# A new head, an own order for iterations 0 to 7 and products of cleared tiles on TensorE in a fused attention and feed-forward kernel

### What is the reference?

```python
# x (8, 1024, 256), 16 heads of 64; layernorm over the last axis
def attn(x):
    bias = rel_table[clip(s - t + 16, 0, 32)]            # per head
    q, k, v = (einsum('btc,hcd->bhtd', x, W) for W in (Wq, Wk, Wv))
    scores = q @ k.T / 8 + bias                          # causal mask
    return softmax(scores) @ v @ Wp + bp
def ffn(x):
    xr, xk = mix(x, x_prev, mu_r), mix(x, x_prev, mu_k)
    return sigmoid(xr @ W_r.T) * (relu(xk @ W_k.T) ** 2 @ W_v.T)
x = x + layernorm(attn(layernorm(x)))
x = x + layernorm(ffn(layernorm(x)))
```

### What does the change do?

The head is written out by itself in place of iterations -2 and -1. The weights of q and k are loaded ahead of the tokens, and those of v behind them. The maxima over partitions are found by a transpose, a reduction, a diagonal and a product with ones on TensorE and VectorE; no `partition_all_reduce` is left. ScalarE normalises the first tokens and scales the bands. The parts of the weights that only later pairs want are scaled and split on ScalarE and GpSimd instead of VectorE. The projections of the head and its nine fills use more PSUM banks than before, and the v projections come after the first tile of scores. The scales of Wp and of the feed-forward weights are found together in iteration 1, and these weights are split by ScalarE in iterations 3 and 4 and by GpSimd in 4 and 5. Iterations 0 to 7 have an order of their own (`early`) on every engine, which takes one PSUM bank or the other for a projection in another sequence. In the head TensorE also makes 38 products of a cleared 128x128 with a cleared 128x512 tile (`keep_busy`), whose results nobody reads. Iterations 8 to 63 and the closing part keep their order.

```diff
-SCALES_READY, WP_SCALES_READY, FFN_SCALES_READY = 5, 11, 22
+QK_READY, V_READY, LATE_READY = 4, 8, 25
+LATE = 1
...
+START = [("q0", -2, 2), ("k0", -2, 3), ("q1", -2, 4), ("k1", -2, 5), ("q0", -1, 0), ("q1", -1, 1), ("k0", -1, 0),
+         ("k1", -1, 1), ("v0", -2, 0), ("v1", -2, 1), ("v0", -1, 0), ("v1", -1, 1)]
+START_ORDER, QK_ORDER = ("q0", "k0", "q1", "k1"), ("q0", "q1", "k0", "k1")
...
+        banks = [misc[0][:], misc[1][:], score_ps[1][:, 0], score_ps[1][:, 1], score_ps[0][:, 0], score_ps[0][:, 1]]
+        top_ps = max_ps[:, 0]
+        head_ps = [misc[0][:], misc[1][:], max_ps[:, 1], score_ps[0][:, 1]]
...
+            load_weights(0)
+            load_weights(1)
+            for half in range(2):
+                rows = slice(half * HALF, (half + 1) * HALF)
+                sp.dma_start(x0[:, rows], x_rows[rows].rearrange("g p c -> p g c")).then_inc(x0_in[half], 16)
...
+            load_weights(2)
+            load_head(NB)
+            held(band_out, 32)
...
+            load_shift(-1, 1, 1, 0)
+            load_head(NB + 1)
+            transpose_head(-2)
+            load_values(-1, 1)
...
+            def turn_tops(case, src, scratch):
+                count = src.shape[1]
+                pe.wait_ge(top_ready, case + 1)
+                pe.transpose(scratch[0:count, 0:P], src, ident[:]).then_inc(top_spread, 1)
+            def spread_tops(case, count, scratch):
+                pe.wait_ge(top_spread, 4 * case + 3)
+                pe.matmul(scratch[:, P:P + count], ones[0:count, :], top_diag[0:count, 0:count], start=True,
+                          stop=True).then_inc(top_spread, 1)
...
+            def first_fill(f):
+                if f == 0:
+                    pe.wait_ge(ones_ready, 3)
+                    pe.wait_ge(band_scaled, 1)
+                    pe.wait_ge(proj_hi, 4)
+                elif f < 3:
+                    pe.wait_ge(proj_lo, 4)
+                elif f < 6:
+                    pe.wait_ge(fill_used, f - 2)
+                elif f == 8:
+                    pe.wait_ge(vec_setup, V_READY - 3)
+                else:
+                    pe.wait_ge(fill_used, f - 1)
+                fill_tile(fill_ps[f], f, -1)
...
+            def keep_busy(count):
+                for _ in range(count):
+                    pe.matmul(score_ps[1][:, 0], shift_all[0][:, 0:P], shift_all[0][:, 0:512], start=True, stop=True)
+            pe.wait_ge(ident_ready, 2)
+            pe.wait_ge(cleared, 4)
+            keep_busy(16)
+            turn_tops(0, top[:, 0:2], top_ps)
+            spread_tops(0, 2, top_ps)
+            keep_busy(14)
+            for g in range(5):
                 transpose_heads(g)
+                if g < 4:
+                    keep_busy(2)
+            project_qk("q0", -2, 0, 0)
+            transpose_heads(5)
+            transpose_heads(6)
+            project_qk("k0", -2, 0, 0)
+            transpose_heads(7)
+            project_qk("q1", -2, 0, 0)
+            project_qk("k1", -2, 0, 0)
             pe.wait_ge(cleared, 6)
...
+            first_fill(0)
+            first_fill(1)
+            first_fill(2)
+            project_qk("q0", -1, P, 0)
+            first_fill(3)
+            transpose_maxima(0, -1)
+            first_fill(4)
+            project_qk("q1", -1, P, 0)
+            first_fill(5)
+            pe.wait_ge(shift_ready[0], 1)
+            turn_tops(1, top[:, 2:3], top_ps)
+            first_fill(6)
+            spread_tops(1, 1, top_ps)
+            project_qk("k0", -1, P, 0)
+            first_fill(7)
+            project_qk("k1", -1, P, 0)
+            first_fill(8)
+            score(-1, 1, 1, 0, -1)
+            transpose_maxima(1, -1)
+            project_v("v0", -2, 0, 0, 0)
+            project_v("v1", -2, 2, 0, 0)
+            project_v("v0", -1, 4, 0, 0)
+            project_v("v1", -1, 6, 0, 0)
+            def early(n):
+                m, par, at, has = n // 2, n % 2, n % NPAIR, parts_of(n)
+                pair = (at + LEAD) % NPAIR
+                ring = (n + LEAD) // NPAIR % 2 * T
+                if has["prev"]:
+                    weigh_values(2, m, par, 1)
+                if has["next"]:
+                    fill(m, par, 0, at)
+                if has["att"]:
+                    score(m, par, 0, 1, at)
+                if n == LATE:
+                    late_turn(n)
+                    late_spread(n)
+                if has["prev"]:
+                    weigh_values(3, m, par, 1)
+                if has["qkv"]:
+                    project_qk("q0", n, pair * P, ring)
+                if has["att"]:
+                    score(m, par, 0, 2, at)
+                    score(m, par, 0, 3, at)
+                if has["next"]:
+                    fill(m, par, 1, at)
+                if has["qkv"]:
+                    project_qk("q1", n, pair * P, ring)
+                if has["next"]:
+                    fill(m, par, 2, at)
+                if has["att"]:
+                    score(m, par, 0, 4, at)
+                    score(m, par, 0, 5, at)
+                if has["next"]:
+                    fill(m, par, 3, at)
+                if has["att"]:
+                    weigh_values(0, m, par, 0)
+                if has["qkv"]:
+                    project_v("v0", n, 4 * par, pair // 2 * 2 * P, ring)
+                if has["next"]:
+                    transpose_maxima(0, n)
+                if has["att"]:
+                    score(m, par, 0, 6, at)
+                if has["next"]:
+                    fill(m, par, 4, at)
+                if has["qkv"]:
+                    project_qk("k0", n, pair * P, ring)
+                if has["next"]:
+                    fill(m, par, 5, at)
+                if has["att"]:
+                    score(m, par, 0, 7, at)
+                    score(m, par, 0, 8, at)
+                if has["next"]:
+                    fill(m, par, 6, at)
+                if has["qkv"]:
+                    project_v("v1", n, 4 * par + 2, pair // 2 * 2 * P, ring)
+                if has["att"]:
+                    score(m, par, 0, 9, at)
+                if has["next"]:
+                    fill(m, par, 7, at)
+                if has["att"]:
+                    weigh_values(1, m, par, 0)
+                    score(m, par, 0, 10, at)
+                if has["next"]:
+                    fill(m, par, 8, at)
+                if has["qkv"]:
+                    project_qk("k1", n, pair * P, ring)
+                if has["att"]:
+                    score(m, par, 0, 11, at)
+                if has["next"]:
+                    transpose_maxima(1, n)
+                    score(m, par, 1, 0, at)
...
+            def split_late():
+                act.wait_ge(vec_setup, LATE_READY)
+                for k in range(2):
+                    act.wait_ge(split_lo, W_SPLITS)
+                    nc.scalar.activation(wp_f32[k], wp_f32[k], ACT.Copy, scale=wp_scale[:]).then_inc(rest_scaled, 1)
+                    act.wait_ge(rest_scaled, 2 + k + 1)
+                    nc.scalar.copy(wp_split[:, 0, 4 * k:4 * k + 4, :], wp_f32[k]).then_inc(split_hi, 1)
+            def split_ffn():
                 for i in range(3):
...
+                    nc.scalar.activation(ffn_f32[:, i], ffn_f32[:, i], ACT.Copy, scale=ffn_scale[:, i:i + 1]
+                                         ).then_inc(rest_scaled, 1)
+                    act.wait_ge(rest_scaled, 2 + 2 + i + 1)
+                    nc.scalar.copy(ffn_split[:, 0, i], ffn_f32[:, i]).then_inc(split_hi, 1)
...
+            def first_norm(g):
+                act.wait_ge(x0_root, 12 * (g // HALF + 1))
+                act.wait_ge(x0_in[g // HALF], 16)
+                nc.scalar.activation(x0[:, g, :], x0[:, g, :], ACT.Identity, bias=bias0[:, g:g + 1],
+                                     scale=r0[:, g:g + 1]).then_inc(x0_ready, 1)
...
+            def split_values():
+                act.wait_ge(vec_setup, V_READY)
+                act.wait_ge(weights_in[2], 16)
+                nc.scalar.activation(w_f32[:, 2], w_f32[:, 2], ACT.Copy, scale=w_scale[:, 2:3]).then_inc(rest_scaled, 1)
+                act.wait_ge(rest_scaled, 2)
+                nc.scalar.copy(w_split[:, 0, 2, :, 0:FIRST], w_f32[:, 2, :, 0:FIRST]).then_inc(split_hi, 1)
+            def split_rest(i):
+                rest = w_f32[:, i, :, FIRST:H * D]
+                if i == 1:
+                    nc.scalar.activation(rest, rest, ACT.Copy, scale=w_scale[:, 1:2]).then_inc(rest_scaled, 1)
+                    act.wait_ge(rest_scaled, 1)
+                elif i == 0:
+                    act.wait_ge(q_scaled, 1)
+                nc.scalar.copy(w_split[:, 0, i, :, FIRST:H * D], rest).then_inc(split_hi, 1)
...
+            def row_tops(case, count, scratch):
+                dve.wait_ge(top_spread, 4 * case + 1)
+                dve.tensor_reduce(top_row[0:count, :], scratch[0:count, 0:P], AX.X, ALU.max).then_inc(top_spread, 1)
+            def diag_tops(case, count):
+                dve.wait_ge(top_spread, 4 * case + 2)
```

(260 more changed lines are left out.)

1367 lines of the change are left out of this document (737 added, 630 removed).

### What does the profiler show before the change?

The page is one execution under the profiler, slowest core; times in us unless marked ns, Lnnn a source line. Parts: engine busy times, 40 slices in busy tenths (PEclk is TensorE's granted clock), DMA queues, the critical chain, the costliest instruction groups (busy, mean ns, idle before and its releaser), DMA issues. The chain is left out here.

```text
span 2204.5 us, 76383 instructions
## 1 busy us (share of the span) xinstructions
PE 2068.1 (94%) x29904; PEld 1390.0 (63%) x29904; DVE 1947.6 (88%) x5227; ACT 1757.1 (80%) x2644; POOL 1798.8 (82%) x1485
## 2 busy tenths in 40 slices
PE   2797999999999999999999999999999999999976
PEld 1354566666666666666667666666666666666655
DVE  8786878999999999999999999999999998898857
ACT  2577888888888888888888888888888888888844
POOL 4367767889898998898889889988888898888862
PEclk8898999999999999999999999999999999999988
DMA  7111212233223222322322333222322322221251
GB/s 177 35 45 30 50 36 71 60 74 79 62 60 68 70 65 72 79 72 53 74 62 67 69 79 76 58 64 62 73 67 75 79 55 58 56 66 55 67 125 41
DMA packets 337606, 147.99 MB, mean 67 GB/s; under 512 B 173024, under 2 KB 336480, under 8 KB 337248
## 3 DMA queue, kind: packets, MB, share of 16 engines
q1 hardware_dynamic: 337248, 143.11, 26.6%
HBM read 25.04 MB, written 43.06 MB: 31 GB/s over the span
## 5 line engine op out<-in xcount | busy, mean ns | idle before, releaser
L1837 POOL TENSOR_TENSOR probs<-probs_f,probs 128x1024 f16<-128x1024 f32 (+3 forms) x704 | 1116.4, 1601 | 185.5 <-ACT probs L1040 178.1
L1020 ACT ACTIVATE probs_f<-score_ps,score_unit 128x1024 f32<-128x1024 f32 (+3 forms) x704 | 619.9, 881 | 278.9 <-DVE score_ps L1361 125.3
L1343 DVE TENSOR_REDUCE row_max<-max_ps 128x2 f32<-128x1024 f32 (+2 forms) x640 | 629.6, 1001 | 11.0 <-PE max_ps L719 10.9
L1040 ACT CAST probs<-probs_f 128x1024 f16<-128x1024 f32 (+3 forms) x704 | 573.3, 814 | 18.4
L753 PE MATMUL misc<-v_pair,probs 128*128 128x65 f16 x4608 | 440.4, 194 | 1.7 <-issue 1.7
L754 PE MATMUL misc<-v_pair,probs 128*128 128x64 f16 x4608 | 439.2, 193 | 0.0
L755 PE MATMUL misc<-v_pair,probs 128*128 128x65 f16 x4608 | 438.4, 193 | 0.0
L753 PEld LDWEIGHTS misc<-v_pair,probs 128*128 128x128 f16 x4608 | 418.0, 97 | 28.0 <-issue 22.2
L754 PEld LDWEIGHTS misc<-v_pair,probs 128*128 128x128 f16 x4608 | 419.2, 98 | 0.9
L755 PEld LDWEIGHTS misc<-v_pair,probs 128*128 128x128 f16 x4608 | 419.2, 98 | 0.0
L640 PE MATMUL misc<-xT,w_split 128*128 128x512 f16 x1536 | 368.2, 383 | 21.0 <-DVE q_lo L1302 17.1
(11 more groups left out here) (201 smaller groups left out, 3827.3 us busy)
## 6 DMA issues: line engine op xcount, KB each, us to landing
v_pair<-v_calc SPq DMA_DIRECT2D x64, 516.0 KB, 3.9
o_scratch<-o_stage SPq DMA_DIRECT2D x128, 256.0 KB, 3.2
xh<-x SPq DMA_DIRECT2D x56, 128.0 KB, 3.2
x_res<-x SPq DMA_DIRECT2D x56, 128.0 KB, 2.6
out<-tail SPq DMA_DIRECT2D x56, 128.0 KB, 1.7
shift_all<-shift_row SPq DMA_DIRECT2D x256, 1.0 KB
probs<-wqkv SPq DMA_DIRECT2D x1, 3072.0 KB, 12.8
probs<-band_scratch SPq DMA_DIRECT2D x8, 144.0 KB, 6.4
```

What stands on the lines that cost most here:

```text
L1020: nc.scalar.activation(dst, score_ps[t % 2][:, :, 0:width], ACT.Exp, scale=score_unit[:]).then_inc(exp_done, 1)
L1040: nc.scalar.copy(dst, src).then_inc(hi_done, 1)
L1343: last = dve.tensor_reduce(dst[:, :, i % 4:i % 4 + 1], max_ps[:, :, col:col + width], AX.X, ALU.max)
L1837: pool.tensor_tensor(low, copy_of(par + ahead, t)[:, 0:2 * width], high, ALU.subtract).then_inc(lo_done_pool, 1)
```

### What were the times without the change?

| quantity | value |
|---|---|
| median of 3 runs (range) | 2209.36 us (2208.81 to 2209.72) |
| profiled execution, its span | 2206.79 us, 2204.5 us |
| mean granted TensorE clock | 0.98 |
| busy: TensorE, VectorE, ScalarE, GpSimd | 94%, 88%, 80%, 82% |
| TensorE matmuls busy before 10 us, and from 40 to 50 us | 0 us, 0 us |
| granted clock from 40 to 50, 80 to 100, 160 to 180 us | 0.50, 0.74, 0.73 |
| first `partition_all_reduce` (GpSimd) | starts at 25.59 us |
| first tile of scores starts | 81.34 us |

### Did it help?

New time over old: 0.9772, so faster.

The changed kernel takes 2159.03 us (median of 4 runs, 2157.61 to 2161.04) against 2209.54 us beside it: ratio 0.9772, 95% interval 0.9755 to 0.9789, some 50 us saved.

A forecast was written before the change was run, and what follows sets the result against it. TensorE was taken to bound the kernel from iteration 8 on, so gains must come from the first 337 us: 2209.4 - 28 (head) - 24 (iterations 0 to 7) = 2157 us, 8 times in 10 between 2138 and 2180.

The forecast's parts named there:

- The head, forecast 28 us: Before iteration 0: its start moves from 83 to near 55 us, 28 us saved after giving 3 us back.
- VectorE's block of weight splits would go from the path: Head: the change takes VectorE's three 128x1536 weight splits, some 20 us, from ahead of the work TensorE needs.
- its excess (19.54 against some 6.2 us) lay beside GpSimd's scaling: Head: the splits' time beyond 6.2 us of 19.54 us lies beside GpSimd's 8.83 us band scaling.
- the v projections would leave the path: Head: the change takes the v projections from the path to iteration 0; no separate size given.
- Iterations 0 to 7, forecast 24 us: Iterations 0 to 7: 24 us saved of 254 us, from the reduction's hole and the new order.
- The reduction's 11.6 us: Iteration 2: the hole around the reduction over partitions, with ScalarE idle for 11.58 us, goes as a whole.
- "a good half" of 20 us: Iterations 0 to 7: the new order finds a good half of the about 20 us left besides the reduction's hole.
- The idle time, which the forecast took as the thing to win: Iterations 0 to 7: TensorE is busy for 222.46 us of 254 us, so 32 us are idle.
- the slow clock, which it named without a price: Iterations 0 to 7: at a granted clock of 0.93, some TensorE busy time is slow clock; no size given.
- Iterations 8 to 63 unchanged: From iteration 8 on: order unchanged, TensorE bound at 1781 us for 56 iterations, so no gain there.
- The products of cleared tiles cost nothing: Cleared-tile products on TensorE: they fill waits, hold the clock up and cost about nothing.
- The way to the other side: Early iterations each 4 us longer (32 us), only 20 us of the head saved: 2221 us; slower given 0.02.

### Why was the prediction right?

Predicted were 2157 us, between 2138 and 2180, and 0.96 for faster; measured were 2159.03 us, 0.9772 of the time before. The two sources that the forecast named, the head and iterations 0 to 7, gave the gain. Of its terms the new order was sized too low, a loss in iteration 0 was not in it, and the head came out 2.4 us short. These nearly cancel, so that the time was met within 2 us is in part luck.

**The main cause.** All of the gain that is the change's lies ahead of iteration 8: 46.0 us at a fixed point of that iteration (VectorE's maximum of its second fill, called its mark here). What the medians have beyond that, 50 us in all, is within the scatter of the unchanged stretch behind it (1855.8 and 1858.9 us in two executions of the changed kernel). The gain has three parts, and a loss of some 10 us in iteration 0 against them:

1. A shorter head, 25.6 us at the first fill of iteration 0 (58.35 us for 83.90 us). The largest piece that a run took apart was contention between VectorE and GpSimd. Three 128x1536 splits took 19.54 us on VectorE while GpSimd scaled the bands; with these two scalings alone moved to ScalarE they took 5.28 us, the first tile of scores came 11.2 us earlier, and the kernel before took 2195.46 for 2211.63 us (12 to 22 us by the interval). The Trainium skill's page "SBUF — State Buffer", section "SBUF: two separate sides", says that VectorE and GpSimd share a pair of ports under an exclusive lock held for a whole instruction, under which a VectorE operation with two inputs in SBUF and a GpSimd operation that reads SBUF block each other. The traces agree: beside GpSimd operations of 8.83 and 8.85 us two of the splits took 8.92 and 8.96 us, and without them 1.76 us in the mean. No run took the other 14 us of the head apart; the maxima without GpSimd, the order of the loads and the PSUM banks changed together.
2. The reduction over partitions in iteration 2: 11.8 us. With it replaced by a copy, and nothing else, the kernel before took 2199.82 for 2211.63 us (8 to 15 us by the interval), and iteration 2 fell from 41.3 to 29.5 us. GpSimd was busy 0.39 us with it but idle 6.21 us ahead of it and 7.36 us behind it with nothing that the profile shows to wait for. The Trainium skill's "GPSIMD Engine Reference", section "Instruction dispatch", gives about 6 us for loading a kernel's code at its first call, with no instruction of its own in the profile. The 6.21 us agree with this in size, but they stand ahead of the third such reduction of the program (5.96 us ahead of the second), not of the first alone. No run here shows the cause of the 6.21 or of the 7.36 us.
3. The order of iterations 0 to 7: 18 to 19 us. With the new head but the old order the kernel took 2178.21 us. In the profiled executions TensorE idled 14.6 us in iterations 2 to 7, mostly behind ScalarE's exponentials, for 3.7 us with the new order, and its granted clock averaged 0.94 for 1.00, worth 8.3 us of busy time.

The runs measured these apart and from different kernels, so they add up only roughly.

**The head, forecast 28 us, to start iteration 0 near 55 us.** It started at 58.35 us. The step that VectorE's block of weight splits would go from the path was right, and so was the forecast that its excess (19.54 against some 6.2 us) lay beside GpSimd's scaling. Wrong was that the v projections would leave the path. The first tile of scores came 31.3 us earlier, but the v projections moved behind it, and the gap from it to the first fill of iteration 0 grew from 2.6 to 8.3 us.

**A hole the forecast didn't have.** Inside iteration 0 TensorE waits 7.19 us for VectorE, which waits 4.07 us for the second block of the next batch and normalises it first. By the second fill only 19.0 us of the head's 25.6 us were left. It can't simply be moved: with that norm placed behind the second and third tile the mark came 5.8 us earlier, but the load of the third block, which uses the same buffer, was issued 9 us later, VectorE waited 11.37 us for it, and the kernel took 6.5 us more.

**Iterations 0 to 7, forecast 24 us.** In the forecast's own windows these eight gained 21 us (233 for 254 us). The two gains it named were larger than that. The reduction's 11.6 us were sized well (11.8 us by the run that took it out). The order was sized too low: "a good half" of 20 us, 12.4 us in the sum, against 18 to 19 us measured. The idle time, which the forecast took as the thing to win, was sized about right (10.9 us in iterations 2 to 7); the slow clock, which it named without a price, made the rest (8.3 us there). Against this, iteration 0 lost some 10 us that no term had: 6.6 us up to its mark by the hole above, and 3.6 us from there to the mark of iteration 1 (35.0 for 31.4 us). Of these 3.6 us, 2.9 us are longer matmuls at a granted clock of 0.87 for 0.93: the clock averaged 0.71 in the 5 us from 70 us on, just behind the hole, and 0.69 from 95 to 106 us, where TensorE waited 2.7 us for VectorE's search for the maxima of Wp and of the feed-forward weights.

**Iterations 8 to 63 unchanged.** Right: 1781 us in both.

**The products of cleared tiles cost nothing.** Right, as far as the times tell; but that they hold the clock up matters for nothing either. Without them six projections took 2.77 us for 1.46 us, as at the lower clock, and the time was 0.9774 for 0.9772 of that before, since the first fill waits for ScalarE, which waits for the bands' load. Nor do they hold it up for long: with them six later projections of the head took 2.74 us.

**The way to the other side** was that the swapped bank and the splits on GpSimd would lengthen each iteration by 4 us. Iterations 1 to 7 got 1.7 to 4.7 us shorter, and the one with the reduction 12.8 us. The splits on GpSimd (6.16 us for two) ran while VectorE reduced tiles in PSUM, and those reductions kept their 1.20 to 1.23 us.

### What carries over to other kernels?

Look first for pairs of slow operations that run side by side on VectorE and GpSimd in SBUF: with the two scalings moved from GpSimd to ScalarE, VectorE's splits beside them took 14.3 us less. Price a GpSimd reduction over partitions by the idle time on both sides of it and by what it costs when it is taken out (11.8 us here), not by its 0.39 us. Price the granted clock beside the idle time: an order that removed 10.9 us of waits also won 8.3 us of busy time. When an operation is moved back in one engine's order, check which buffer it holds and which load waits for that buffer.

### What did the runs show of the hardware that was not expected?

- A 128x1536 split with two inputs took 1.76 us (5.28 us for three) beside an idle GpSimd, and 8.92 and 8.96 us beside GpSimd operations of 8.83 and 8.85 us on SBUF; reductions of 128x1024 from PSUM beside GpSimd splits kept their 1.20 to 1.23 us.
- GpSimd stood idle 5.96 us ahead of the second and 6.21 us ahead of the third reduction over partitions of one program, each with nothing in the profile to wait for.
- With the old order TensorE waited at most 1.3 us at a time in iterations 2 to 7, and the granted clock still averaged 0.94; with waits of at most 0.6 us it was 1.00. But the same iteration 5 with the same waits (the longest 1.3 us) ran at 0.94 in the kernel before (30.86 us) and at 1.00 without the reduction of iteration 2 (29.29 us), so the waits alone do not decide it.
- The products of cleared tiles moved the slow stretch of the head more than they removed it. With them six projections took 1.46 us at 22.38 us and 2.74 us at 34.85 us; without them 2.77 us at 22.54 us and 1.47 us at 34.81 us.
- The granted clock of a short window can't be trusted alone in the head: without the cleared products the window from 20 to 30 us reads 1.00, while those six projections took twice their time.
